# Elimination beside loads on Trainium2: loads in order of use, the modulation in two parts, a signed root row, and side work on new slots

## The chip, the cores and the metric

The kernel runs on the eight cores of one Trainium2 chip, each with its own copy of the weights and its own rows of the input; the cores don't exchange data. The time is device microseconds of the slowest core. A profiled execution is read on its slowest core, here core 6. Engines are called PE (matmul), DVE (vector), ACT (scalar), POOL (GpSimd) and SP (the engine that issues the plain DMAs).

## The reference, cut to what matters

Two layers on x of shape (2, 1024, 288), with a condition vector of 288 per batch:

```python
U, _ = qr(P)                                  # P is 288 x 64
v = silu(cond) @ W.T + b                      # 2016 angles
R = expm(skew(v))                             # 64 x 64
x = x + ((x @ U) @ R - x @ U) @ U.T
sh_msa, sc_msa, g_msa, sh_mlp, sc_mlp, g_mlp = split(silu(c) @ w_mod + b_mod, 6)
xn = ln(x) * (1 + sc_msa) + sh_msa
q, k, v = heads(xn @ w_qkv + b_qkv)           # 16 heads of 18
o = softmax(ln(q, g_q) @ ln(k, g_k).T * 18 ** -0.5) @ v
x = x + g_msa * (o @ w_proj + b_proj)
h = gelu((ln(x) * (1 + sc_mlp) + sh_mlp) @ w1 + b1)
out = x + g_mlp * (h @ w2 + b2)
```

## The kernel before, in words

Each core computes 256 of the 2048 rows of the output, and keys and values of the 1024 tokens of its batch. The program is written engine by engine, with semaphores; every engine runs its list strictly in order, so the order in the code is the order on the chip.

**Elimination.** U isn't formed. PE builds Z = PᵀP and M, the top 64 x 64 of P, with a second matrix beside each, and DVE eliminates both in eight blocks of eight columns. A block is a `CYCLE` of eleven slots: eight steps, and three slots for the trip of the block through PE. A Z step is `z_pivot` (reciprocal of the diagonal, line 1643), `z_product` (1652) and `z_subtract` (1662). An M step runs `M_LAG` (4) slots later and needs the scaled row of the Z step with the same number: ACT takes the root of each reciprocal (`root`, 718) and scales the row by it (`r_row`, 725); then DVE chooses by the sign of the M diagonal between adding and subtracting that row, in three instructions, `m_positive` (1672), `m_remainder` (1679) and `m_row` (1685), and goes on with `m_reciprocal` (1691), `m_product` (1699) and `m_subtract` (1715). The trip: `z_scale`, PE turns the block's columns (`update_z`, 1082 and 1084), DVE copies the rows (`keep_z_rows`, 1726), PE updates Z (1089), DVE masks the next block (`spread_z`, 1615), PE spreads it over the partitions (`rep_z`, 1069), DVE loads it (`load_z`, 1628), while ACT copies the block's own two columns (`own_z`, 704). M has the same trip one lag later, with `own_m` (712) on ACT. POOL follows with `inverse_rows` for each finished block. When all blocks are done, DVE forms `W_sb` and the rest of the program (rotation, q, k, v, attention from 171 us, projection and MLP from 197 us) can start.

**Side work.** Everything that doesn't need the elimination is written between its steps. On PE, `beside_elimination(b)` is called once per block, after `rep_m(b)` and ahead of `update_z(b)`; `gap(n)` runs n pieces of a generator (12 pieces of the angles, 14 of the coordinates x·P, 14 of the basis times the weights, then the 126 passes of x times w_qkv), placed by `GAPS`; `keep_clock` runs matmuls whose results nobody reads. The matrix exponential takes twelve rounds, each a matmul group on PE and a copy by ACT (`keep_x`). On ACT and DVE, `beside_elimination` is called with a slot number, and hard-coded numbers say which piece of work comes in which slot; in the old code the three trip slots have no number (`BESIDE` is 10), so the old 46 is slot 50 of the chain.

**Loads.** SP issues them: P, cond, w_mod, x transposed, w_qkv, W_fold, the own tokens, then small rows. Then it waits for the modulation rows of the gates and spreads them; waits, and loads w1 and w_proj; waits for the angles, copies them to `fold` and loads w2; spreads the bias rows `cb`; and last writes three rows into w_h and three into x_h ("fix rows"), which the last pass of each x·w_qkv unit needs. The low halves of the split weights are made by POOL with DMAs that add onto the target.

A DVE line of one slot, as an example of the order:

```python
dve.wait_ge(r_row_ok, s + 1)
dve.tensor_tensor(m_rest[:, k:BLK + 1], r_rows[:, b % 2, k, k:BLK + 1], m_blk[:, k, k:BLK + 1], ALU.subtract).then_inc(m_rest_ok, 1)
```

## Time and profile before

| | us |
|---|---|
| time before, median of 3 runs (lowest, highest) | 232.22 (230.0, 237.28) |
| the profiled execution's own time | 232.43 |
| its span on core 6 (the other cores 223.5 to 226.5) | 230.6 |
| busy: PE, DVE, ACT, POOL | 195.8, 154.6, 131.3, 69.2 |

The profiled execution took 232.43, of which 230.6 lie between the first and the last instruction of the slowest core. Busy shares are means over stages with different limits: the elimination ends at 132.4, the attention begins at 171. A row of a timeline gives start, length, engine, source line, operation, what is written from what, and in brackets how long the engine had stood idle before it and what ended that.

### The profile page before, as it was taken

The numbers are of one execution on the slowest core, as the hardware profiler recorded it, in microseconds if no ns is written. First come the engines' busy times: TensorE is split into PE (matmuls) and PEld (weight loads), VectorE is DVE, ScalarE is ACT, GpSimd is POOL, SyncE is SP. The second block draws the span as 40 slices with busy tenths as digits, with TensorE's granted clock in tenths as the row PEclk, the third lists the DMA queues.
The fourth block names the chain that finished last, engine by engine and source line by source line (L and its number), as shares of the span: only waits on it lengthen the run. The fifth ranks groups of instructions, "written<-read, shape, count | busy, mean of one in ns | idle before, by whom it ended". The sixth has DMA issues, their size and how long they took to land.

```text
span 230.6 us, 4799 instructions; the slowest of 8 cores (223.5 to 230.6 us)
## 1 busy us (share of the span) xinstructions
PE 195.8 (85%) x1505; PEld 122.1 (53%) x1505; DVE 154.6 (67%) x799; ACT 131.3 (57%) x362; POOL 69.2 (30%) x160
## 2 busy tenths in 40 slices
PE   0929969999983999989999697997979999877990
PEld 0915747875652455355665364664333342667870
DVE  0693488278887684586878829889888631686921
ACT  2731566099999738952437324575658889404600
POOL 2771066000066913320011104114735345050000
PEclk9985755799999555555555899679999999999997
DMA  1999999978877889913002000000000000000001
GB/s 25 185 232 290 231 224 259 188 82 173 197 231 101 28 40 107 112 19 38 4 1 19 0 3 0 1 0 0 3 3 0 4 1 6 3 0 0 3 27 31
DMA packets 9125, 16.57 MB, mean 72 GB/s; under 512 B 2110, under 2 KB 6887, under 8 KB 8808
## 3 DMA queue, kind: packets, MB, share of 16 engines
q1 hardware_dynamic: 7592, 13.48, 29.5%
q0 software_dynamic: 1504, 2.73, 10.0%
q8 instruction: 14, 0.23, 0.4%
q14 instruction: 15, 0.12, 0.2%
HBM read 12.43 MB, written 0.29 MB: 55 GB/s over the span
## 4 chain that ended last, share of the span: by engine, by line
PE 39%; SPq 22%; DVE 14%; ACT 10%; issue 7%; DMA 4%; POOL 1%; POOLq 0%; ACTq 0%; DVEq 0%
SPq L391 9%; PE ps L1211 8%; SPq L377 5%; DMA a_mod<-in_w 4%; PE ps L1456 4%; PE ps L1600 3%; PE ps L1592 3%; PE ps L1442 2%; PE ps L1257 2%; PE ps L1430 2%; ACT a_prob L1016 2%; SPq L398 2%; DVE a L1882 2%; SPq L375 2%; PE ps L1214 1%
## 5 line engine op out<-in xcount | busy, mean ns | idle before, releaser
L1312 PE MATMUL ps<-ident 128*128 128x128 f32 x230 | 39.5, 327 | 0.0
L1016 ACT ACTIVATE a_prob<-ps 128x1024 f32<-128x1024 f32 x32 | 31.4, 1027 | 10.0 <-PE ps L1442 10.0
L1312 PEld LDWEIGHTS ps<-ident 128*128 128x128 f32 x230 | 34.5, 231 | 4.6 <-issue 3.9
L1211 PE MATMUL ps<-a_wh,a_x 128*128 128x288 f16 x72 | 23.5, 395 | 0.0
L1456 PE MATMUL ps<-a_prob,a_x 128*32 128x256 f32 x256 | 20.2, 391 | 1.0 <-ACT a_prob L1016 1.0
L718 ACT ACTIVATE inv_root<-z_rcp 64x1 f32<-64x1 f32 x64 | 12.4, 194 | 10.8 <-DVE z_rcp L1643 10.5
L725 ACT ACTIVATE r_rows<-z_blk,inv_root 64x9 f32<-64x9 f32 (+3 forms) x64 | 18.1, 286 | 0.0
L729 ACT ACTIVATE a<-ps 128x288 f32<-128x288 f32 (+7 forms) x28 | 10.6, 388 | 9.1 <-PE ps L1214 6.4
L1662 DVE SCALAR_TENSOR_TENSOR z_blk<-z_prod,z_rcp,z_blk 64x63 f32<-64x63 f32 (+6 forms) x56 | 14.5, 258 | 0.9
L1715 DVE SCALAR_TENSOR_TENSOR m_blk<-m_prod,m_rcp,m_blk 64x64 f32<-64x64 f32 (+6 forms) x56 | 14.4, 257 | 0.4
L1442 PE MATMUL ps<-a_mod 64*128 64x256 f16 x128 | 13.7, 273 | 0.7 <-DVE a_mod L1954 0.4
L1211 PE MATMUL ps<-a_wh,a_prob 128*128 128x288 f16 x36 | 14.3, 396 | 0.0
L1672 DVE SCALAR_TENSOR_TENSOR m_pos<-m_blk 64x9 f32<-64x9 f32 (+7 forms) x63 | 10.0, 158 | 4.1 <-ACT m_blk L713 3.0
L1652 DVE TENSOR_TENSOR z_prod<-z_blk 64x63 f32<-64x63 f32 (+6 forms) x56 | 11.0, 196 | 1.9 <-ACT z_blk L704 1.9
L1685 DVE SCALAR_TENSOR_TENSOR w_rows<-m_pos,m_rest 64x9 f32<-64x9 f32 (+7 forms) x63 | 10.1, 160 | 2.2
L1211 PEld LDWEIGHTS ps<-a_wh,a_x 128*128 128x128 f16 x72 | 8.3, 122 | 5.2 <-issue 1.1
L1726 DVE COPY z_rows<-ps 8x192 f32<-8x192 f32 x7 | 2.4, 343 | 12.6 <-PE ps L1084 12.6
L547 POOL TENSOR_TENSOR inv_sq<-inv_root 64x8 f32<-64x8 f32 x8 | 3.1, 388 | 25.4 <-ACT inv_root L718 25.3
L1643 DVE RECIPROCAL z_rcp<-z_blk 64x1 f32<-64x1 f32 x64 | 9.7, 152 | 1.1
L1691 DVE RECIPROCAL m_rcp<-w_rows 64x1 f32<-64x1 f32 x63 | 9.5, 151 | 1.1
L1112 PE MATMUL ps<-a_mod,silu 96*32 96x288 f32 x36 | 6.2, 687 | 4.8 <-DMA a_mod<-in_w_mod 4.8
L1699 DVE TENSOR_TENSOR m_prod<-m_blk,w_rows 64x64 f32<-64x64 f32 (+6 forms) x56 | 10.2, 182 | 0.0
(335 smaller groups left out, 467.9 us busy)
## 6 DMA issues: line engine op xcount, KB each, us to landing
a_prob<-in_W_fold SPq DMA_DIRECT2D x1, 2304.0 KB, 26.7
a_mod<-in_w_mod SPq DMA_DIRECT2D x1, 1944.0 KB, 13.1
a_prob<-in_w SPq DMA_DIRECT2D x1, 1296.0 KB, 6.3
a_x<-in_x_own SPq DMA_DIRECT2D x1, 1152.0 KB, 35.4
a_mod<-in_w SPq DMA_DIRECT2D x1, 1152.0 KB, 14.4
a_x<-in_x_t SPq DMA_DIRECT2D x1, 1024.0 KB, 15.4
a_w<-in_w_qkv SPq DMA_DIRECT2D x1, 864.0 KB
a_w<-a_prob POOLq DMA_DIRECT2D x3, 216.0 KB, 6.2
```

The source lines that it names most:

```text
L377: sp.dma_start(to[REM * g:REM * g + REM, 2, :], src[2 * P128:H, :]).then_inc(signal, 16)
L391: sp.dma_start(Pt_two[D * r:D * r + D, :], P_t).then_inc(rows_loaded, 16)
L718: act.activation(inv_root[:, s:s + 1], z_rcp[:, s:s + 1], ACT.Sqrt).then_inc(z_root, 1)
L725: act.activation(r_rows[:, b % 2, k, k:BLK + 1], z_blk[:, b % Z_SLOTS, k, k:BLK + 1], ACT.Copy, scale=inv_root[:, s:s + 1]).then_inc(r_row ...
L1016: act.activation(prob[:, n % SLOTS, :], ps[:, slot:slot + 2, :].rearrange("p a q -> p (a q)"), ACT.Exp, scale=HD ** -0.5).then_inc(exp_don ...
L1211: pe.matmul(to, xs[:, c, tokens], w[:, c, cols], start=(pas == 0), stop=False)
L1312: pe.matmul(ps[:, bank, 0:P128], ident[:, :], ident[:, :], start=True, stop=True)
L1442: mm = pe.matmul(ps[:, 2 * (n % 2) + e, OWN * h:OWN * h + OWN], k_op[rows, 2 * u + h, tile(t)], q_op[rows, 2 * u + h, :], start=True, stop ...
L1456: mm = pe.matmul(ps[32 * h:32 * h + 32, 4 + u // 2, OWN * (u % 2):OWN * (u % 2) + OWN], v_op[:, t, HG * u + h, :], prob[:, n % SLOTS, at:a ...
L1652: dve.tensor_tensor(z_prod[:, 0:n, 0:n + 2], blk[:, k + 1:BLK, k:k + 1].broadcast_to([D, n, n + 2]), blk[:, k:k + 1, k + 1:BLK + 2].broadc ...
L1662: dve.scalar_tensor_tensor(out=rest, in0=z_prod[:, 0:n, 0:n + 2], scalar=z_rcp[:, s:s + 1], in1=rest, op0=ALU.mult, op1=ALU.subtract, reve ...
L1715: dve.scalar_tensor_tensor(out=rest, in0=m_prod[:, 0:n, 0:n], scalar=m_rcp[:, s:s + 1], in1=rest, op0=ALU.mult, op1=ALU.subtract, reverse1 ...
```

## The change

- *Loads.* SP loads the first two of six column blocks of w_mod (SH_MSA, SC_MSA), then w_qkv, x transposed and the own tokens, then the other four blocks under a semaphore of their own, then W_fold and the small rows. The six fix rows are issued next, each group behind its wait, then w1 and w_proj (behind the second modulation product), fold, w2, the gate rows and the bias rows.
- *Modulation in two parts.* PE makes the two early blocks in its block 0 and their columns at once, the four late ones in block 3 and their columns in block 4. ACT's `keep_mod` becomes `keep_mod` in slot 6 and `keep_late_mod` in slot 33; DVE's column sums stand in slots 6 and 50.
- *Signed root row.* ACT takes roots of the Z diagonal in two halves per block (`half_roots`) and of the reciprocals once per block (`inverse_roots`); 64 single roots and 64 row scalings are gone. DVE joins the sign bit of the M diagonal to the root with two integer operations in one instruction (`m_sign`) and forms the row as M row times signed root plus Z row. An M step has one DVE instruction less. `own_z` moves from ACT to DVE, `z_product` to the end of the slot before, `M_LAG` from 4 to 5.
- *Another arena.* The late modulation rows and the bias rows lie in the arena of the head squares, so ACT's first copy of an x·w_qkv unit no longer waits for the gate and bias loads.
- *New slots.* Side work of ACT and DVE has new slot numbers, all of them slots of the chain; PE's gaps, rounds and idle matmuls are set anew (idle matmuls in the elimination from 80 to 15, pieces run in gaps from 118 to 128). POOL adds the low weights and low x ahead of the fold step, and the low w1, w_proj and w2 later.

```diff
-M_LAG = 4
+M_LAG = 5
+HALF = BLK // 2
...
 CHAIN_SLOTS = CYCLE * BLOCKS + M_LAG
-WEIGHT_SLOTS = (33, 34, 35, 36, 37, 39, 41, 48, 49, 52)
-EXPM_SLOTS = (46, 47, 50, 55, 56, 57, 60, 65, 66, 70, 75, 76)
+MODROW_AT, CENTRED_AT, SHIFT_AT = 6, 6, 6
+WEIGHTS_AT = (8, 8, 8, 8, 8, 9)
+HIGH_X_AT = (13, 18, 23, 25, 26, 27)
+WSUMS_AT, BIAS_AT, LATE_MOD_AT = 19, 30, 33
+TOKENS_AT = (14, 14, 16, 16, 16, 18, 21, 23)
+Z0_AT, MEANS_AT, ANGLES_AT = (41, 47), 30, 45
+PT_AT, PW_AT, HIGH_PW_AT, LOW_AT, SKEW_AT = 38, (50, 64, 74), 77, 48, 50
+SCALE_SLOTS = (47, 48, 48, 51, 52, 54, 55, 55, 64, 66)
+EXPM_SLOTS = (50, 53, 59, 59, 63, 66, 68, 70, 79, 80, 83, 84)
+COLUMNS_AT, WEIGHT_SUM_AT, LATE_COLUMNS_AT, LOW_MEANS_AT, GAINS_AT = 6, (7, 8, 9), 50, 36, 46
...
-CHAIN_IDLE = ((7, 0, 1, 5, 3, 1, 2), (4, 14, 2, 1, 3, 1, 3), (4, 10, 0, 1, 3, 0, 0), (0, 10, 0, 4, 0, 0, 1)) + ((0, 0, 0, 0, 0, 0, 0),) * 4
...
+GAPS = ((0, 0, 0, 0, 0, 0),
+        (0, 0, 0, 0, 0, 0),
+        (0, 1, 3, 3, 0, 1),
+        (3, 1, 1, 2, 4, 1),
+        (0, 1, 0, 2, 1, 2),
+        (1, 4, 2, 1, 1, 3),
+        (3, 2, 1, 2, 2, 1),
+        (3, 0, 0, 4, 5, 2))
+ROUNDS_BESIDE, ROUNDS_IN_TRIP, ROUND_GAPS = (0, 0, 0, 0, 2, 3, 2, 2), (0, 0, 0, 0, 1, 1, 1, 0), (4, 8, 3, 5, 2, 5, 7, 13)
+BEFORE_ROUNDS = (0, 0, 0, 10, 0, 0, 4, 0)
+CHAIN_IDLE = ((1, 0, 0, 0, 2, 0, 0),
+              (1, 9, 2, 0, 0, 0, 0),
+              (0, 0, 0, 0, 0, 0, 0),
+              (0, 0, 0, 0, 0, 0, 0),
...
@@ -380,13 +407,15 @@
             sp.dma_start(P_top[:, :], P[0:D, :]).then_inc(p_loaded, 16)
             sp.dma_start(cond_sb[:, :, 0], cond_t).then_inc(cond_loaded, 16)
             sp.dma_start(bm_cols[:, :, :], b_mod_cols).then_inc(mod_loaded, 16)
-            sp.dma_start(w_mod_sb, w_mod.rearrange("(c p) n -> p c n", p=KC)).then_inc(mod_loaded, 16)
-            three(xT, x_t, xt_loaded)
+            wm, early = w_mod.rearrange("(c p) n -> p c n", p=KC), 2 * H
+            sp.dma_start(w_mod_sb[:, :, 0:early], wm[:, :, 0:early]).then_inc(mod_loaded, 16)
             three(wqkv, w_qkv, wqkv_loaded)
             sp.dma_start(wqkv[BIAS_ROW:BIAS_ROW + 1, 2, :], b_qkv.partition_broadcast(1)).then_inc(wqkv_loaded, 16)
+            three(xT, x_t, xt_loaded)
+            sp.dma_start(x_tok, x_own.rearrange("(t p) f -> p t f", p=P128)).then_inc(x_loaded, 16)
+            sp.dma_start(w_mod_sb[:, :, early:6 * H], wm[:, :, early:6 * H]).then_inc(late_mod_loaded, 16)
             sp.dma_start(Wf, W_fold.rearrange("(c p) n -> p c n", p=KC)).then_inc(wf_loaded, 16)
             sp.dma_start(bf[:, :], b_fold).then_inc(wf_loaded, 16)
-            sp.dma_start(x_tok, x_own.rearrange("(t p) f -> p t f", p=P128)).then_inc(x_loaded, 16)
...
-            sp.wait_ge(cols_psum, 1)
-            three(w1_sb, w1, w1_loaded)
-            three(w_proj_sb, w_proj, wp_loaded)
-            sp.wait_ge(angles_kept, 1)
-            sp.dma_start(fold[:, :], v_sb[0:97:32, :]).then_inc(fold_loaded, 16)
-            sp.dma_start(w2_sb, w2.rearrange("(m p) n -> p m n", p=P128)).then_inc(w2_loaded, 16)
-            sp.wait_ge(cb_kept, 1)
-            for g in range(3):
-                sp.dma_start(cb[:, H * g:H * g + H], cb_rows[32 * g:32 * g + 1, :].unsqueeze(1).broadcast_to([1, P128, H])).then_inc(cb_loaded, 16)
             sp.wait_ge(wsums_step, 3)
             for r, part in enumerate((0, 1, 0)):
                 sp.dma_start(w_h[REM3 + r:REM3 + r + 1, 2, :], sum_hl[0:65:32, part, :]).then_inc(fix_loaded, 16)
             sp.wait_ge(mrow_step, 2)
             for r, part in enumerate((0, 0, 1)):
                 sp.dma_start(x_h[REM3 + r:REM3 + r + 1, 2, :], mean_rows[:, part, :]).then_inc(fix_loaded, 16)
+            sp.wait_ge(modrow_psum, 2)
+            three(w1_sb, w1, w1_loaded)
+            three(w_proj_sb, w_proj, wp_loaded)
+            sp.wait_ge(angles_kept, 1)
+            sp.dma_start(fold[:, :], v_sb[0:97:32, :]).then_inc(fold_loaded, 16)
+            sp.dma_start(w2_sb, w2.rearrange("(m p) n -> p m n", p=P128)).then_inc(w2_loaded, 16)
+            sp.wait_ge(mod_kept, 2)
+            for r in range(2):
+                row = D + 32 * r
+                sp.dma_start(gate[:, r, :], late_rows[row:row + 1, 0:H].unsqueeze(1).broadcast_to([1, P128, H])).then_inc(gate_loaded, 16)
+            sp.wait_ge(cb_kept, 1)
+            for g in range(3):
+                sp.dma_start(cb[:, H * g:H * g + H], cb_rows[32 * g:32 * g + 1, :].unsqueeze(1).broadcast_to([1, P128, H])).then_inc(cb_loaded, 16)
...
@@ -579,8 +608,12 @@
             inverse_rows(0)
             for c in range(3):
                 centre_heads(c)
+            inverse_rows(1)
+            low_w()
             low_x()
-            inverse_rows(1)
+            pool.wait_ge(wsums_step, 2)
+            pool.tensor_tensor(sum_hl[:, 1, :], sum_rows[:, :], sum_hl[:, 0, :], ALU.subtract).then_inc(wsums_step, 1)
+            inverse_rows(2)
             pool.wait_ge(fold_loaded, 16)
             pool.wait_ge(wf_loaded, 32)
...
-            def root(s):
-                act.wait_ge(z_rcp_ok, s + 1)
-                act.activation(inv_root[:, s:s + 1], z_rcp[:, s:s + 1], ACT.Sqrt).then_inc(z_root, 1)
-            def r_row(s):
-                b, k = divmod(s, BLK)
-                act.wait_ge(z_root, s + 1)
-                act.wait_ge(z_own, b + 1)
-                act.activation(r_rows[:, b % 2, k, k:BLK + 1], z_blk[:, b % Z_SLOTS, k, k:BLK + 1], ACT.Copy,
-                               scale=inv_root[:, s:s + 1]).then_inc(r_row_ok, 1)
+            def diagonal_of(b):
+                return z_blk[:, b % Z_SLOTS, :, :].rearrange("p a j -> p (a j)")[:, 0:BLK * (BLK + 2):BLK + 3]
+            def half_roots(b, half):
+                cols = slice(HALF * half, HALF * half + HALF)
+                act.wait_ge(z_rcp_ok, BLK * b + HALF * half + HALF)
+                act.wait_ge(z_sub_ok, subs(BLK * b + HALF * half + HALF - 2))
+                wait(act, q_ok, BLK * (b - 1))
+                act.activation(roots[:, b % 2, cols], diagonal_of(b)[:, cols], ACT.Sqrt).then_inc(roots_ok, 1)
+            def inverse_roots(b):
+                cols = slice(BLK * b, BLK * b + BLK)
+                act.wait_ge(z_rcp_ok, BLK * b + BLK)
+                act.activation(inv_root[:, cols], z_rcp[:, cols], ACT.Sqrt).then_inc(z_root, 1)
             def copy(to, src, signal, scale=1.0):
...
                 act.activation(mod_rows[:, 2 * P128:3 * P128].rearrange("p (r f) -> p r f", r=4),
-                               ps[:, 7, 2 * P128:H].unsqueeze(1).broadcast_to([P128, 4, REM]), ACT.Copy).then_inc(mod_kept, 1)
+                               ps[0:D, 7, 2 * P128:H].unsqueeze(1).broadcast_to([D, 4, REM]), ACT.Copy).then_inc(mod_kept, 1)
+            def keep_late_mod():
+                act.wait_ge(modrow_psum, 2)
+                act.activation(late_rows[:, 0:2 * P128], ps[:, 6, 0:2 * P128], ACT.Copy)
...
                 if b == 0:
                     basis_means()
-                    modulation(7, MOD_BLOCKS, cols_psum)
-                elif b == 1:
...
-                elif b == 2:
+                    modulation(7, FIRST_MOD, mod_loaded)
+                    modulation_columns(0)
+                if b == 1:
                     weight_sums()
-                elif b == 3:
+                if b == 2:
                     shifted_bias()
-                else:
-                    if b == 4:
-                        lower_half()
-                        gap(2)
-                        token_means()
-                        skew_matrix()
-                        gap(1)
-                    for n in EXPM_BLOCKS[b - 4]:
-                        expm_round(n)
-                        gap(ROUND_GAPS[b - 4])
-                    if b == 6:
-                        basis_column()
+                if b == 3:
+                    pe.wait_ge(cb_kept, 1)
+                    modulation(6, LAST_MOD, late_mod_loaded)
+                if b == 4:
+                    modulation_columns(1)
+                gap(BEFORE_ROUNDS[b])
+                if b == 2:
+                    token_means()
+                if b == 4:
+                    lower_half()
...
+                    if ROUNDS_IN_TRIP[b]:
+                        expm_round(sum(ROUNDS_BESIDE[:b + 1]) + sum(ROUNDS_IN_TRIP[:b]))
...
             rotate(0)
...
+            def own_z(b):
+                wait(dve, wplus_step, 5 * (b - Z_SLOTS + 1))
+                both = ps[0:D, 0, 0:2 * D].rearrange("p (s c) -> p s c", s=2)[:, :, BLK * b:BLK * b + BLK]
+                dve.tensor_copy(z_blk[:, b % Z_SLOTS, :, BLK:BLK + 2].rearrange("p a s -> p s a"), both).then_inc(z_own, 1)
...
+                b, k = divmod(s, BLK)
                 wait_column(dve, m_loaded, m_sub_ok, s)
+                dve.wait_ge(roots_ok, 2 * b + k // HALF + 1)
+                dve.tensor_scalar(q_signed[:, k:k + 1].bitcast(I32), m_blk[:, k, k:k + 1].bitcast(I32), SIGN_BIT, roots[:, b % 2, k:k + 1].bitcast(I32),
+                                  ALU.bitwise_and, ALU.bitwise_or).then_inc(q_ok, 1)
+            def m_row(s):
+                b, k = divmod(s, BLK)
                 if k == 0:
-                    dve.wait_ge(m_own, s // BLK + 1)
-                row = m_blk[:, k, k:BLK + 1]
-                dve.scalar_tensor_tensor(out=m_pos[:, k:BLK + 1], in0=m_blk[:, k, k:k + 1].broadcast_to([D, BLK + 1 - k]), scalar=0.0, in1=row,
-                                         op0=ALU.is_ge, op1=ALU.mult)
-            def m_remainder(s):
-                b, k = divmod(s, BLK)
-                dve.wait_ge(r_row_ok, s + 1)
-                dve.tensor_tensor(m_rest[:, k:BLK + 1], r_rows[:, b % 2, k, k:BLK + 1], m_blk[:, k, k:BLK + 1], ALU.subtract).then_inc(m_rest_ok, 1)
-            def m_row(s):
-                k = s % BLK
-                dve.wait_ge(m_rest_ok, s + 1)
-                dve.scalar_tensor_tensor(out=w_rows[:, k, k:BLK + 1], in0=m_pos[:, k:BLK + 1], scalar=2.0, in1=m_rest[:, k:BLK + 1],
-                                         op0=ALU.mult, op1=ALU.add).then_inc(m_row_ok, 1)
+                    dve.wait_ge(m_own, b + 1)
+                dve.wait_ge(q_ok, s + 1)
+                dve.scalar_tensor_tensor(out=w_rows[:, k, k:BLK + 1], in0=m_blk[:, k, k:BLK + 1], scalar=q_signed[:, k:k + 1],
+                                         in1=z_blk[:, b % Z_SLOTS, k, k:BLK + 1], op0=ALU.mult, op1=ALU.add).then_inc(m_row_ok, 1)
             def m_reciprocal(s):
...
@@ -1806,24 +1850,24 @@
                 if before is not None and before < D - 1:
                     m_subtract(before)
                 if zs is not None:
-                    z_product(zs)
-                if go:
-                    m_positive(ms)
-                    m_remainder(ms)
-                    m_row(ms)
-                if zs is not None:
                     z_subtract(zs)
                 if go:
-                    m_reciprocal(ms)
-                    m_product(ms)
+                    m_sign(ms)
+                    m_row(ms)
                 if z_trip == 0:
                     keep_z_rows(b)
                 if z_trip == 1:
                     spread_z(b + 1)
+                    own_z(b + 1)
                 if z_trip == 2:
                     load_z(b + 1)
                 if z_step_of(slot + 1) is not None:
                     z_pivot(z_step_of(slot + 1))
+                if go:
+                    m_reciprocal(ms)
+                    m_product(ms)
+                if z_step_of(slot + 1) is not None:
+                    z_product(z_step_of(slot + 1))
```

## Rows read from the trace of the kernel before

**Rows 1.** The page's part 4: the chain that ended last, by engine.

```profile
PE 39%; SPq 22%; DVE 14%; ACT 10%; issue 7%; DMA 4%; POOL 1%; POOLq 0%; ACTq 0%; DVEq 0%
```

**Rows 2.** Stretches by elimination block: length, busy (instructions), clock, DMA share, GB/s.

```profile
7.64:25.56 17.92, 13.16 (x71) 9.66 (x71) 11.36 (x70) 6.39 (x31) 8.32 (x30) 0.73 1.00 250
25.56:46.56 21.00, 18.81 (x114) 14.53 (x118) 14.31 (x84) 10.76 (x34) 7.45 (x13) 0.66 1.04 224
46.56:59.41 12.85, 12.27 (x152) 8.85 (x155) 10.25 (x78) 12.85 (x47) 0.00 (x0) 1.00 0.85 143
59.41:72.03 12.62, 10.84 (x102) 7.12 (x93) 10.96 (x79) 12.54 (x39) 4.84 (x14) 1.00 0.84 196
72.03:90.39 18.36, 15.47 (x64) 7.68 (x65) 12.99 (x84) 11.97 (x43) 10.20 (x16) 0.55 0.78 49
90.39:107.55 17.16, 15.58 (x71) 8.07 (x70) 10.52 (x79) 11.50 (x35) 4.52 (x13) 0.50 0.60 70
107.55:120.45 12.90, 12.90 (x69) 8.16 (x68) 10.42 (x80) 5.26 (x27) 0.99 (x5) 0.50 0.01 3
120.45:132.39 11.94, 10.30 (x57) 6.12 (x55) 10.40 (x78) 6.68 (x28) 1.86 (x6) 0.66 0.14 9
132.39:170.65 38.26, 33.07 (x270) 18.82 (x271) 29.79 (x88) 21.54 (x37) 11.14 (x15) 0.91 0.00 1
```

**Rows 3.** Timeline of DVE: late steps; in brackets idle before, releaser.

```profile
21.40 0.35 DVE L1726 COPY z_rows<-ps 8x192 f32<-8x192 f32 x1 [3.61 <-PE ps L1084]
...
29.41 0.75 DVE L1748 TENSOR_REDUCE w_sum<-a_w 128x32 f32<-128x576 f32 x1 [1.53 <-DMA a_w<-in_b_qkv]
...
44.18 0.34 DVE L1726 COPY z_rows<-ps 8x192 f32<-8x192 f32 x1 [3.87 <-PE ps L1084]
...
88.23 0.34 DVE L1726 COPY z_rows<-ps 8x192 f32<-8x192 f32 x1 [2.23 <-PE ps L1084]
...
98.37 0.16 DVE L1672 SCALAR_TENSOR_TENSOR m_pos<-m_blk 64x9 f32<-64x9 f32 x1 [1.75 <-ACT m_blk L713]
```

**Rows 4.** Timeline of PE: the two modulation calls and the turn to columns.

```profile
17.52 3.11 PE L1112 MATMUL ps<-a_mod,silu 96*32 96x288 f32 x24 [4.76 <-DMA a_mod<-in_w_mod]
...
33.32 3.10 PE L1112 MATMUL ps<-a_mod,silu 96*32 96x288 f32 x12
...
36.34 1.44 PE L1120 MATMUL ps<-ident,a 128*128 128x4 f32 x6
```

**Rows 5.** Timeline of DVE: one M step of the last block.

```profile
129.29 0.16 DVE L1672 SCALAR_TENSOR_TENSOR m_pos<-m_blk 64x5 f32<-64x5 f32 x1
129.37 0.15 DVE L1679 TENSOR_TENSOR m_rest<-r_rows,m_blk 64x5 f32<-64x5 f32 x1
...
130.27 0.16 DVE L1672 SCALAR_TENSOR_TENSOR m_pos<-m_blk 64x4 f32<-64x4 f32 x1
```

**Rows 6.** The page's part 5: a group of ACT.

```profile
L725 ACT ACTIVATE r_rows<-z_blk,inv_root 64x9 f32<-64x9 f32 (+3 forms) x64 | 18.1, 286 | 0.0
```

**Rows 7.** Timeline of POOL: centring of one weight chunk, arrival of fold.

```profile
30.67 1.17 POOL L533 TENSOR_TENSOR a_w<-a_w,w_sum 128x576 f32<-128x576 f32 x1
...
65.09 0.31 POOL L587 TENSOR_TENSOR fold_b<-fold,bf 32x64 f32<-32x64 f32 x1 [25.12 <-DMA fold<-a]
```

**Rows 8.** Timeline of ACT: a weight copy, a token sum, the first w1 copy.

```profile
46.77 1.00 ACT L805 ACTIVATE a_wh<-a_w,neg_scale 128x864 f16<-128x864 f32 x1
...
53.55 0.43 ACT L754 ACTIVATE a<-a_x 128x288 f32<-128x288 f32 x1
...
63.90 1.16 ACT L873 ACTIVATE w_h<-a_mod 128x1152 f16<-128x1152 f32 x1
```

**Rows 9.** Timeline of SP's DMA issues: w1, and the six fix rows.

```profile
45.31 2.57 SPq L375 DMA_DIRECT2D a_mod<-in_w  x1
...
76.90 11.14 SPq L418 DMA_DIRECT2D a_wh<-a  x3
...
88.08 5.64 SPq L421 DMA_DIRECT2D a_x<-a  x3
```

258 lines of the change are left out of this document (130 added, 128 removed).

## The prediction

> **What bounds the kernel now.** I read the chain that ended last first: PE 39%, SP's queue 22%, DVE 14% [rows 1]. No engine owns it, and SP's part is the issue of loads in the first 54 us, so the place to look is the stage that waits for loads. That is the elimination: eight blocks of eight Z steps and eight M steps on DVE, with a trip through PE after each block. Cutting the span at the load_z copies gives the second view: blocks of 17.92, 21.00, 12.85, 12.62, 18.36, 17.16, 12.90 and 11.94 us, 124.75 together, from 7.64 to 132.39 [rows 2]. The reader is to see two kinds of block: clean ones near 12.6, and four that are 4.5 to 8.4 too long, some 24 us in all. Behind the elimination nothing is cut by the change but a few matmuls, so its gain has to be found here.
>
> The third view, DVE's timeline, tells what ended last in the long blocks [rows 3]. In blocks 0 and 1 the copy of the turned Z rows waits 3.61 and 3.87 for PE; PE had stood 4.76 for w_mod and then needed 3.11 for the modulation [rows 4]. Block 1 also waits 1.53 for the last w_qkv load and spends three weight sums of 0.75. In block 4 the copy waits 2.23 for PE, in block 5 the first M step waits 1.75 for ACT. In all of these DVE runs its list in order, so a wait in the M half stops the Z half.
>
> **The parts of the change.** *Signed root.* An M step loses one of two DVE instructions that start 0.08 apart (129.29, 129.37); the step takes 0.98 (to 130.27) [rows 5]. 63 steps by 0.08 is 5.0 us. The integer sign operation is not in the old trace; below I bound it by the same 0.08 saved (it costs what m_rest cost, 0.15) and by nothing saved, if two chained operations cost as much as three; I take 0.08, the row of the same tile. Against it: eight own_z copies move from ACT to DVE; one costs between 0.08, the spacing above, and 0.35, the z_rows copy [rows 3], so 0.6 to 2.8, and for a tile of 16 columns I take 1.0, and the larger lag adds one M slot at the end, 0.9. Net 3.1, so a clean block goes from 12.6 to about 12.1, and to 12.4 at the low PE clock: the blocks at granted clock 1.00 took 12.85 and 12.62, one at 0.50 took 12.90 [rows 2].
>
> *ACT relief.* 64 row scalings, 18.1 us [rows 6], and as many single roots leave ACT; 24 short roots come. That is worth nothing by itself, as ACT was seldom last, but it lets ACT's side work end earlier.
>
> *Block 0.* The early third of w_mod is 0.66 MB of the first 0.75; the first 2.1 MB landed by 17.5, so it should land near 11 and no longer be last. PE reaches the modulation at about 11 (in the old run it stood ready at 12.76, and ACT's copies of P now come ahead of any root). Two column blocks cost 3.10, as much as four, 3.11, since the blocks run beside each other [rows 4]. Then ACT's copy (an estimate, 0.6) and the columns, 1.44 [rows 4], so DVE gets them at 16.3, while it would be through slot 6 at about 13. Here the change adds a wait: DVE's column sum now stands in slot 6, and the Z and M steps of slot 7 are queued behind it. Price 3.2. The three weight sums, 2.25, move here from block 1. w_qkv is inside the first 1.95 MB, landing near 17, when the first sum wants it. Sum: 13.0, 3.3, four slots of 1.1 and 0.5 of trip in the first 2.25 gives load_z at 23.9, a block of 16.3 instead of 17.92.
>
> *Block 1.* POOL centres the chunks at about 1.5 each (1.17 and a small product [rows 7]) from 19 on; ACT follows with eight weight copies, 1.00 each and a little overlapped [rows 8], to 27.9; then one x half (1.0), the block's first half of roots, two token sums (0.9 each from passes of 0.43 [rows 8]) and only then own_m(1), at 31.3. DVE wants it in slot 16, at 28.8. A wait of 2.5 takes the place of the 3.87, the 1.53 and the sums: 14.6 instead of 21.00.
>
> *Block 2.* Clean, 12.4, and 0.6 for W_fold: with 224 to 250 GB/s [rows 2] its last byte is 8.2 MB deep and lands near 43, bf behind it, and PE asks at about 47. Sum 13.0; up to 2 more if bf comes last.
>
> *Block 3.* The new cost of the split. ACT's copy of the late modulation is put in slot 33, but PE makes that product only behind rep_m(3), which waits for slot 36. Behind ACT's wait stand half_roots(3,0) and own_m(3), which DVE wants in slot 38. PE then owes ten short pieces and three more before it turns Z. At full clock the product takes 1.55 (half of 3.10) and the block 15, at half clock 3.1 and 17.7; most idle matmuls are gone (15 in the constants against 80), so either may be. I take 16 against 12.62.
>
> *Block 4.* fold is issued behind w1 and w_proj, then POOL, PE and ACT pass lower half, skew matrix and two rounds of the exponential back and forth before Z is turned; ACT does three w1 copies (1.16 each [rows 8]) in between. I count ACT's keep_low at 75, keep_skew at 79 and the turn at 82.5, where DVE would be ready at 78: 3.1 late on a clean 12.4, so 15.5 instead of 18.36. fold's old wait, 25.12 of POOL [rows 7], goes, but nothing waited behind POOL.
>
> *Blocks 5 to 7.* w_proj and the first w2 part fall into one slot, eight copies and by those of [rows 8] some 5.6 us of ACT, but own_m(5) is wanted only four slots later: 13.3, 12.8 and 12.3, the last with its extra slot.
>
> Sum: 16.3, 14.6, 13.0, 16.0, 15.5, 13.3, 12.8 and 12.3 are 113.8 instead of 124.75, 11.0 less. *Behind the chain* 48 input passes are left before and 38 after (counted in the gap lists); ten at 0.12 (33.07 us for 270 [rows 2]) are 1.2. The bias arena, the gate rows and the later cb rows cost nothing: they are wanted first behind the elimination, which hides them, and are issued by about 75; without that cover they would cost between nothing and the 18.6 that w1 took from issue to use [rows 8, 9]. The profiled execution took 232.43 (span 230.6); the median shown is 232.22, the same within 0.1%. 232.4 less 12.2 is 220.
>
> On the clock, the rows show PE at 1.00 in blocks 2 and 3 with many idle matmuls and at 0.50 in blocks 5 and 6 [rows 2]. The Trainium skill, TensorE: Matmul & The Clock Gate, Part 1, says that the throttled state is the default and that activity releases it. That speaks against dropping the idle matmuls: by it block 3 is the 17.7 one and the time 222; by the full clock it would be 219.
>
> **Rivals.** *All covers hold.* Block 0 comes to 15.3 and the seven others to 12.3, since ACT's side work has the room of [rows 6] and every slot is later than its load. 101.4 for the chain, 23.4 less, and 1.2: 208. For it: blocks 2, 3 and 6 were that clean before. Against it: the slot 6 and slot 33 waits are in the order of the code and can't vanish.
>
> *The new waits stand at their upper ends.* x_own late by 2 at own_m(1), bf late by 2, block 3 at 17.7, block 4 as long as before (18.36): 8.6 more, 229.
>
> *Slower: SP's queue holds w1 back.* The six fix rows, and the wait for slot 36's mean rows, now stand ahead of w1. Those six took 11.14 and 5.64 to issue while POOL's adding transfers were in flight [rows 9], and low_x will be in flight. From 48.5 that gives 59.6, and 65.2 for w1's issue; w1's 18.6 more give 83.8. ACT reaches its first w1 copy in slot 47, at about 71, and keep_low, the skew matrix and two rounds are queued behind: 12.5 and more, block 4 at 28, with the w2 copies pushed into own_m(5), another 2. Time 235. It decides from w1's landing at 71 on; at 83 the gain is gone. Against it: in the old order w1 shared the engines with W_fold's tail and x_own, here it follows them.
>
> **How the numbers follow.** The forecast, 220 with its own range 213 to 227, has 0.53; all covers 0.20; upper ends 0.17; w1 0.10. A measurement of this kernel tells about 2% from no change, so faster means below 227.6, slower above 236.9. Faster: 0.53, 0.20 and a tenth of the third, 0.75; the rest of the third and some of w1, 0.18; slower 0.07. The range, 207 to 231, takes in the first three and leaves out w1.
>
> **What would show it.** Block 0 near 16 with DVE waiting for PE's columns in slot 6; no 4.76 wait of PE for w_mod; block 1 with one wait of some 2.5 for ACT's m_blk copy; block 3 with ACT waiting for the late modulation; block 4 for the expm rounds; the m_sign line with 63 instructions near 0.15, and M steps of 0.90. Wrong if w1's first copy is preceded by a long wait of ACT, if M steps still take 0.98, or if blocks 3 and 4 are both clean.

## The result, and the profile after

The changed kernel takes 236.19 us (median of 4 runs, 235.62 to 236.79), the one before 233.81 (median of 4 with the run that was shown, 230.0 to 237.28): ratio 1.022, 95% interval 1.0126 to 1.0314. Some executions of each kernel are in a slower state of the chip: medians are over all executions and ratios over the fast ones alone, so a ratio can differ from that of the medians. The changed kernel is slower, by 1.3 to 3.1%; 220 was forecast, with 231 as the upper end. The profiled execution took 236.25, its span on core 5 is 234.4.

The windows from one load_z copy to the next, of the changed kernel, and last the stretch behind the elimination; they answer to [rows 2] (columns as there: busy time of the engines, granted clock, DMA share, GB/s):

```profile
7.32:26.41 19.09, 10.55 (x44) 6.56 (x44) 14.21 (x64) 9.26 (x24) 12.68 (x36) 1.00 1.02 263
26.41:42.73 16.32, 12.33 (x64) 8.03 (x64) 10.29 (x71) 13.79 (x48) 3.00 (x8) 1.00 1.03 222
42.73:55.67 12.94, 8.21 (x78) 4.07 (x82) 11.66 (x72) 3.57 (x11) 3.41 (x8) 0.69 0.73 100
55.67:71.06 15.39, 12.75 (x123) 6.46 (x123) 10.47 (x72) 3.25 (x12) 0.00 (x0) 0.70 0.30 84
71.06:91.16 20.10, 14.47 (x63) 8.04 (x63) 11.81 (x79) 14.09 (x27) 7.79 (x18) 0.51 0.86 137
91.16:107.02 15.86, 15.09 (x72) 8.48 (x71) 10.30 (x71) 8.81 (x21) 7.52 (x15) 0.50 0.66 77
107.02:121.09 14.07, 12.10 (x79) 7.40 (x77) 10.20 (x72) 5.73 (x17) 2.48 (x7) 0.68 0.26 33
121.09:134.15 13.06, 9.36 (x54) 5.54 (x52) 11.31 (x76) 3.12 (x13) 1.19 (x6) 0.74 0.13 8
134.15:234.40 100.25, 88.17 (x801) 51.44 (x801) 62.64 (x176) 50.46 (x78) 27.81 (x41) 0.89 0.02 5
```

The chain takes 126.83 instead of 124.75 (forecast 113.8). Against the forecast the blocks are off by +2.8, +1.7, -0.1, -0.6, +4.6, +2.6, +1.3 and +0.8, 13.0 in sum, rounding aside; the stretch behind is 2.0 longer where 1.2 less was forecast, 3.2 more. That is the whole 16. Blocks 2 and 3 came out as forecast, block 1 is 4.7 shorter than before, block 0 1.2 longer.

These are the slowest cores, and in the kernel before the slowest core was unlike the others. Its block 1 took 21.00, that of the other seven cores of the same execution 15.2 to 19.2, and their chains 118.3 to 122.8 instead of 124.75. In the changed kernel the chains of all eight cores take 125.5 to 128.7. Between the medians of the eight cores the chain is 5.7 longer (121.4, 127.1), most of it in block 6 (12.3, 16.1) and block 7 (11.2, 13.1).

VectorE's timeline, the instructions that waited or were long (start, duration, line, shapes; in brackets the idle time before and its releaser); it answers to [rows 3]:

```profile
17.48 0.17 DVE L1787 TENSOR_TENSOR mod_cols<-ps,bm_cols 128x6 f32<-128x6 f32 x1 [3.83 <-PE ps L1142]
...
20.61 0.90 DVE L1730 TENSOR_TENSOR m_prod<-m_blk,w_rows 64x25 f32<-64x25 f32 x1
...
22.60 1.22 DVE L1716 SCALAR_TENSOR_TENSOR w_rows<-m_blk,q_signed,z_blk 64x5 f32<-64x5 f32 x1
...
25.26 1.22 DVE L1716 SCALAR_TENSOR_TENSOR w_rows<-m_blk,q_signed,z_blk 64x4 f32<-64x4 f32 x1
...
40.29 0.34 DVE L1757 COPY z_rows<-ps 8x192 f32<-8x192 f32 x1 [4.70 <-PE ps L1105]
...
64.76 0.20 DVE L1707 TENSOR_SCALAR q_signed<-m_blk,roots 64x1 int32<-64x1 int32 x1 [3.45 <-ACT roots L742]
...
77.47 0.22 DVE L1646 TENSOR_TENSOR m_mask<-ps,ident 64x64 f32<-64x64 f32 x1 [1.70 <-PE ps L1123]
...
88.22 0.34 DVE L1757 COPY z_rows<-ps 8x192 f32<-8x192 f32 x1 [5.39 <-PE ps L1105]
```

The waits of 3.83 (block 0) and 3.45 (block 3) are two that the prediction named; that of 5.39 (block 4) for TensorE it put at 3.1. The 4.70 of block 1 it did not name: it had the old 3.87 of that place gone. In blocks 5 and 6 the same copy waits 3.77 and 2.19, before it was 1.87 and 1.07. The three long instructions of block 0 are no waits by the profile: instructions of the same kind and nearly the same shape take 0.16 to 0.22. All eight cores have these three, at 0.81 to 1.08, 1.22 and 1.22. GpSimd's timeline beside them:

```profile
20.31 1.16 POOL L562 TENSOR_TENSOR a_w<-a_w,w_sum 128x576 f32<-128x576 f32 x1
...
22.64 1.16 POOL L562 TENSOR_TENSOR a_w<-a_w,w_sum 128x576 f32<-128x576 f32 x1
...
25.30 1.16 POOL L562 TENSOR_TENSOR a_w<-a_w,w_sum 97x576 f32<-97x576 f32 x1
```

Each long instruction ends within 0.04 of the end of one of these. One M step of the last block, from one sign to the next, answers to [rows 5]:

```profile
131.96 0.20 DVE L1707 TENSOR_SCALAR q_signed<-m_blk,roots 64x1 int32<-64x1 int32 x1
132.20 0.22 DVE L1716 SCALAR_TENSOR_TENSOR w_rows<-m_blk,q_signed,z_blk 64x4 f32<-64x4 f32 x1
...
132.96 0.20 DVE L1707 TENSOR_SCALAR q_signed<-m_blk,roots 64x1 int32<-64x1 int32 x1
```

The step takes 1.00. The step of the same size before took 0.97 (130.27 to 131.24). Two instructions that start 0.24 apart, with 0.25 to the next, took the place of three that started 0.08 and 0.19 apart, with 0.19 to the next: 0.49 for 0.46.

### The profile page after: what moved, and what is told of

It reads as the page before. It is cut to its first block, busy times and chain, and to the rows that moved or that the text cites. A ratio compares the mean times of both kernels' runs of the same rounds, so it can differ in the third digit from the quotient of the medians.

```text
span 234.4 us, 4398 instructions; the slowest of 8 cores (229.1 to 234.4 us)
## 1 busy us (share of the span) xinstructions
PE 185.4 (79%) x1381; PEld 108.0 (46%) x1381; DVE 153.4 (65%) x745; ACT 113.7 (49%) x251; POOL 68.6 (29%) x160
## 4 chain that ended last, share of the span: by engine, by line
PE 52%; DVE 30%; issue 5%; ACT 5%; DMA 3%; SPq 1%; POOL 1%; POOLq 0%; ACTq 0%; DVEq 0%
PE ps L1233 8%; DVE w_rows L1716 5%; PE ps L1486 4%; PE ps L1336 3%; DMA a_mod<-in_w_mod 3%; DVE m_blk L1746 3%; DVE q_signed L1707 3%; PE ps L1631 3%; PE ps L1133 3%; PE ps L1623 3%; PE ps L1472 2%; DVE z_blk L1699 2%; PE ps L1460 2%; PE ps L1282 2%; ACT a_prob L1037 2%
## 5 line engine op out<-in xcount | busy, mean ns | idle before, releaser
L750 ACT ACTIVATE a<-ps 128x288 f32<-128x288 f32 (+6 forms) x26 | 9.9, 392 | 18.5 <-PE ps L1236 15.6
L1716 DVE SCALAR_TENSOR_TENSOR w_rows<-m_blk,q_signed,z_blk 64x9 f32<-64x9 f32 (+7 forms) x63 | 16.9, 268 | 2.8
L1336 PE MATMUL ps<-ident 128*128 128x128 f32 x100 | 18.1, 339 | 0.0
L1336 PEld LDWEIGHTS ps<-ident 128*128 128x128 f32 x100 | 15.9, 242 | 2.6 <-issue 2.2
L1707 DVE TENSOR_SCALAR q_signed<-m_blk,roots 64x1 int32<-64x1 int32 x63 | 12.7, 202 | 4.6 <-ACT roots L742 3.5
L1116 PE MATMUL ps<-ident,w_rows 64*8 64x64 f32 x14 | 2.7, 292 | 14.2 <-DVE w_rows L1716 14.2
L1699 DVE SCALAR_TENSOR_TENSOR z_blk<-z_prod,z_rcp,z_blk 64x63 f32<-64x63 f32 (+6 forms) x56 | 13.1, 235 | 0.2
L742 ACT ACTIVATE roots<-z_blk 64x4 f32<-64x4 f32 x16 | 3.2, 201 | 19.4 <-DVE z_rcp L1680 19.4
L1689 DVE TENSOR_TENSOR z_prod<-z_blk 64x63 f32<-64x63 f32 (+6 forms) x56 | 9.4, 167 | 0.0
L679 POOL TENSOR_TENSOR a_x<-tv,rstd 128x288 f32<-128x288 f32 x8 | 5.3, 666 | 12.3 <-DVE tv L1935 12.3
```

The lines of the kernel that those rows point to most:

```text
L750: act.activation(to, src, ACT.Copy, scale=scale).then_inc(signal, 1)
L1336: pe.matmul(ps[:, bank, 0:P128], ident[:, :], ident[:, :], start=True, stop=True)
L1699: dve.scalar_tensor_tensor(out=rest, in0=z_prod[:, 0:n, 0:n + 2], scalar=z_rcp[:, s:s + 1], in1=rest, op0=ALU.mult, op1=ALU.subtract, reve ...
L1707: dve.tensor_scalar(q_signed[:, k:k + 1].bitcast(I32), m_blk[:, k, k:k + 1].bitcast(I32), SIGN_BIT, roots[:, b % 2, k:k + 1].bitcast(I32), ...
L1716: dve.scalar_tensor_tensor(out=w_rows[:, k, k:BLK + 1], in0=m_blk[:, k, k:BLK + 1], scalar=q_signed[:, k:k + 1], in1=z_blk[:, b % Z_SLOTS, ...
```

## Experiments on blocks 0 and 1

Each ratio is against executions of the kernel before that ran beside the experiment; the blocks are those of the slowest core in each run's own profile, where no other core is named.

**The nine idle matmuls.** `CHAIN_IDLE[1]`: `(1, 9, 2, 0, 0, 0, 0)` becomes `(1, 0, 2, 0, 0, 0, 0)`.

> Theory 1, the nine idle matmuls of block 1 stand on the path: they run from 35.30 to 39.51 between the weight sums and the turn of Z, while the vector engine waits 4.70 for that turn. Without them block 1 goes from 16.32 to about 12.1, and the time from 236.2 to about 232. Theory 2, they keep the clock: without them blocks 2 and 3, at a granted 0.69 and 0.70, fall to 0.5 and get 1 to 3 us longer, and the time stays at 234 to 236.

232.73, ratio 1.0053 (1.0012 to 1.0095). Block 1 is 12.58, and the wait of 4.70 is gone:

```profile
37.05 0.35 DVE L1757 COPY z_rows<-ps 8x192 f32<-8x192 f32 x1 [0.55 <-PE ps L1105]
```

Blocks 2 and 3 were 13.50 and 16.39, 0.6 and 1.0 longer; in a later run without the nine they were 12.55 and 15.53, and on other cores of the changed kernel itself they go up to 13.53 and 16.35, so this isn't their price. Theory 1: 3.7 of the loss lay here.

**Sums ahead of the columns.** `WEIGHT_SUM_AT`: `(7, 8, 9)` becomes `(5, 5, 5)`.

> The three weight sums stand in slot 5, ahead of the modulation columns, instead of in slots 7 to 9. Theory 1: the weights have landed by about 14, so the sums (0.73 each, 2.2 together) lie inside the wait of 3.83 for the columns: block 0 goes from 19.09 to about 16.9, the time by 2.2. Theory 2: the weights land only near 17.5; then the sums push the columns back by as much as they saved, and block 0 stays within 0.5.

235.59, block 0 19.93. The sums wait for the last small load of w_qkv, until 17.41:

```profile
17.41 2.07 DVE L1779 TENSOR_REDUCE w_sum<-a_w 128x32 f32<-128x576 f32 x3 [4.78 <-DMA a_w<-in_b_qkv]
```

Theory 2, with block 0 0.8 longer rather than within 0.5: the prediction's "near 17" for w_qkv was right, and slot 5 is too early for the sums.

**Centring one head of 32.** `wq` and `w_sum` in `centre_heads` cut to their first head.

> Leaves out part of the computation: GpSimd's centring takes only the first of the 32 heads of each chunk instead of all (the weights of the others stay uncentred), so each of its three big operations of 1.16 is nearly nothing. Theory 1: GpSimd's operation holds up VectorE, as the three long vector instructions of block 0 (0.90, 1.22, 1.22 where their likes take 0.16, 0.22, 0.21) begin within it each time; they become short, and block 0 goes from 19.09 to about 16.3. Theory 2: the loads that write at 263 GB/s in that stretch make them long; then they stay, and block 0 stays within 0.5.

Block 0 is 15.50, with a wait of 2.86 for the columns, and VectorE's likes of the three long instructions are 0.15, 0.28 and 0.27, though the loads write at 275 GB/s there. So GpSimd holds VectorE up: 0.75, 0.94 and 0.95 more on the three, 2.6. The rest of the 3.6 is the wait, 1.0 shorter. Block 0 is 15.2 to 16.1 on all eight cores of this run, 17.9 to 20.0 on those of the changed kernel. (The Trainium skill, SBUF — State Buffer, Who interferes with whom, says that one port pair is shared by VectorE and GpSimd under an exclusive lock, and that loads use other ports; the trace agrees with both: 1.22 for 0.22 beside GpSimd's 1.16, and 0.28 beside loads at 275 GB/s.) The time of this single run, 231.68, isn't compared.

## Experiments on the signed row

**The old three instructions.** The signed row alone undone: a root and a scaled row per step on ScalarE, `m_positive`, `m_remainder` and `m_row` as before.

> The changed kernel with the signed row alone undone: root and scaled row per step on ScalarE again, three vector instructions per M step again. Theory 1, the two new instructions cost as much as the three old ones and a little more, since each takes an operand of one column per partition (202 and 218 where the old ones took 150 to 160): the M steps of the last block go from 1.03 to about 0.98, the last block from 13.06 to about 12.5, and the time by 2 to 4 down. Theory 2, as predicted: an M step of the old kind is 0.08 longer, so 63 of them cost 5.0, the last block goes to 13.7 and the time up by 4 to 5.

241.19, ratio 1.0416 (1.0249 to 1.0584), some 5 us above the changed kernel; the chains of its eight cores take 129.0 to 134.2, for 125.5 to 128.7. Its M step, of the same size:

```profile
137.87 0.16 DVE L1709 SCALAR_TENSOR_TENSOR m_pos<-m_blk 64x4 f32<-64x4 f32 x1
...
138.84 0.15 DVE L1709 SCALAR_TENSOR_TENSOR m_pos<-m_blk 64x3 f32<-64x3 f32 x1
```

0.97, so theory 1 holds for the step, and the time goes the way of theory 2 for another reason: ScalarE has its 64 scalings back, VectorE waits 2.02, 4.34 and 1.23 for the M columns of blocks 1, 3 and 5, and block 7 is 14.96, with 2.14 of waiting for TensorE's turn of M. The relief of ScalarE, priced at nothing, is worth more in these slots than the row loses.

**Sign with two tensors.**

```diff
-dve.tensor_scalar(q_signed, m_blk[k, k], SIGN_BIT, roots[k], ALU.bitwise_and, ALU.bitwise_or)
+dve.scalar_tensor_tensor(out=q_signed, in0=m_blk[k, k], scalar=SIGN_BIT, in1=roots[k], op0=ALU.bitwise_and, op1=ALU.bitwise_or)
```

> The sign is set by the form with two tensor operands (the sign bit as constant, the root as second tensor) instead of the form with the root as a one-column scalar; nothing else changes. Theory 1, the one-column scalar operand costs some 0.05: the instruction goes from 202 to about 155 ns, the M step from 1.03 to 0.98, 63 steps by 3, the time to about 233. Theory 2, integer operations on one column cost 0.20 in any form: no change within 0.5.

235.16, ratio 1.016 (0.9999 to 1.032). The instruction takes 150 instead of 202, the step of the same size 0.95:

```profile
131.46 0.15 DVE L1707 SCALAR_TENSOR_TENSOR q_signed<-m_blk,roots 64x1 int32<-64x1 int32 x1
...
132.41 0.15 DVE L1707 SCALAR_TENSOR_TENSOR q_signed<-m_blk,roots 64x1 int32<-64x1 int32 x1
```

Theory 1 for the price: 0.05 goes to a one-column operand. Of the 3 us some 1 shows in the time, which the two intervals don't tell apart. The copies of the turned rows wait longer in blocks 3 to 6, 15.5 for 11.6; most of that, 2.4, is block 6, where the granted clock is 0.57 for 0.68.

**Both.** The base of the later runs: no nine idle matmuls, sign with two tensors.

> The nine idle matmuls gone and the sign set with two tensor operands; the base of the three beside it. Theory 1: the blocks that VectorE itself bounds (0, 1, 2 and 7) get 0.4 shorter each than without the nine idle matmuls alone, 231 in all. Theory 2, from block 3 on TensorE is last and takes back whatever VectorE wins: 232 to 233.

229.71, ratio 0.9932 (0.9885 to 0.9978): faster than the changed kernel, and than the kernel before by 0.7%, which is under the 2% that the prediction calls a difference. Blocks 16.89, 13.05, 12.55, 15.53, 19.31, 15.68, 16.01 and 12.64, chain 121.66. Against the run without the idle matmuls, blocks 2 and 7 are 0.95 and 0.49 shorter (0.4 was expected) and block 0 2.65, of which 1.27 is a shorter wait for the columns; block 1 is 0.47 longer, since VectorE now waits 1.06 for ScalarE. Blocks 5 and 6 are 1.8 longer each, at a granted 0.50 and 0.57 for 0.66 and 0.76. That is the clock and not the edit: in the one execution of the changed kernel, block 5 takes 13.89 on core 1 at 0.66, 14.93 on core 6 at 0.60 and 15.86 on core 5 at 0.50, and TensorE is busy for 12.56, 13.96 and 15.09 of it.

## Experiments on blocks 3 to 6

**Late modulation in slot 37.** `LATE_MOD_AT`: 33 becomes 37.

> The copy of the late modulation stands in slot 37 instead of 33, behind the block's own M columns and first roots. Theory 1, as predicted for block 3: the wait of 3.45 for the roots is the cost, so block 3 goes from 15.39 to about 12.4 and the time by 3. Theory 2: TensorE's own order is as late, since it turns Z at 68.22 behind the product and thirteen pieces, whatever ScalarE does; the wait moves to the copy of the turned rows, block 3 stays within 0.5 of 15.39 and the time within 0.5.

236.81, block 3 16.17. The wait for the roots is gone, and TensorE is as late:

```profile
69.55 0.35 DVE L1757 COPY z_rows<-ps 8x192 f32<-8x192 f32 x1 [4.49 <-PE ps L1105]
```

**Pieces of block 3 behind its turn.** On the base, with the slot above: `BEFORE_ROUNDS[3]` 10 becomes 3, `GAPS[3]` becomes `(0, 1, 1, 12, 4, 1)`.

> As the base, and in block 3 ten of the short pieces that TensorE had between the late modulation and the turn of Z stand behind the turn, with ScalarE's copy of the late modulation in slot 37. Theory 1, both together were the cost of block 3 (either alone leaves the other last): block 3 goes from 16.4 to about 13, and the time by 3 below the base. Theory 2: the pieces are needed for what follows, block 4 takes back what block 3 wins, and the time stays within 1 of the base.

230.70, ratio 0.9911 (0.9852 to 0.9969). With the same move, the kernel with both moves (below) has block 3 at 12.44, as forecast for a clean one, and block 4 at 22.03: VectorE waits 3.44 there for the M turn behind the moved pieces. Theory 2. The pieces alone, without slot 37, were not run.

**ScalarE's copies later.** `SCALE_SLOTS` 47 to 66 becomes 54 to 75.

> ScalarE's copies of w1, w_proj and w2 move from slots 47 to 66 to slots 54 to 75. Theory 1, in block 4 the skew copy (83.40, though TensorE had its matrix at 81.98) and the second round's copy (86.79) stand behind w1 copies of 1.15: without them the turn of Z comes about 2.5 earlier and block 4 goes from 20.10 to about 17.6, the time by 2 to 2.5 at most. Theory 2: TensorE's own list at a granted clock of 0.51 is what is late in block 4; the wait shrinks by less than 1, and what is won is lost to the copies in blocks 5 and 6.

238.94. Block 4 gains 0.96, blocks 5, 6 and 7 lose 0.7, 0.9 and 2.6. Theory 2.

**Short pieces out of blocks 4 and 5.** On the base: `ROUND_GAPS` 2, 5, 7, 13 becomes 0, 3, 7, 16, the two gaps around `skew_matrix` go.

> As the base, with seven short pieces taken out of TensorE's list between the M turn and the Z turn of block 4 and six out of block 5's, six of them put into block 7 and seven left for behind the chain; the copies that go with them move to match. Theory 1, TensorE's list is the bound there: 0.5 a piece, block 4 goes from 19.5 to about 16.5 and block 5 from 14 to about 12.7, seven passes behind the chain cost 1 to 1.5, the time is 2.5 to 4 below the base. Theory 2, the trips between TensorE and ScalarE for the matrix exponential are the bound: TensorE waits instead, blocks 4 and 5 stay within 1, and the time is 1 above the base.

231.45; block 4 18.09, block 5 16.62. The wait of block 4 falls by 1.4, not by 3.5, since TensorE now waits for ScalarE. First TensorE, then ScalarE, of this run:

```profile
78.81 0.47 PE L1286 MATMUL ps<-a_expm 64*64 64x64 f32 x2 [2.17 <-ACT a_expm L878]
```

```profile
75.28 1.15 ACT L750 ACTIVATE a_mod<-a_mod 128x1152 f32<-128x1152 f32 x1
76.33 1.15 ACT L896 ACTIVATE w_h<-a_mod 128x1152 f16<-128x1152 f32 x1
77.39 1.15 ACT L750 ACTIVATE w_l<-a_mod 128x1152 f16<-128x1152 f32 x1
78.44 0.31 ACT L878 ACTIVATE a_expm<-ps 64x64 f32<-64x64 f32 x2
```

The skew copy stands behind three w1 copies. So pieces on one engine and copies on the other run side by side, and each hides a part of what the other costs. With the move of block 3 as well:

> The base with both moves, that of block 3 and that of blocks 4 and 5. By the first theories together some 225 to 226, below both kernels; by the second ones 232.

229.49, ratio 0.994 (0.9889 to 0.999): on the slowest core the blocks shift and the chain, 121.35, doesn't. On all its cores it takes 115.0 to 121.8, for 120.7 to 123.7 in the base; the median is 2.4 shorter.

**Both covers of block 4 taken away**, then the late columns too (`modulation_columns(1)` behind `rep_z(5)`), then copies and columns with the pieces left in. `SCALE_SLOTS` is `(47, 53, 53, 56, 57, 58, 60, 64, 70, 75)`.

> As the kernel with the pieces of blocks 4 and 5 taken out, and five of ScalarE's w1 copies behind the block's two rounds (slots 53 to 58). Theory 1, pieces and copies hide each other: block 4 goes from 18.1 to about 16 (the wait of 2.17 for the skew copy goes), the time 2 below. Theory 2, something else is last: block 4 stays above 17.5.

> As the one before, and TensorE's product for the late columns (1.44) behind the turn of Z instead of ahead of the lower half. Theory 1: it stands on the same path, block 4 goes to about 14.5, the time another 1.4 down. Theory 2: the fold that arrives behind w1 is then last (it is added at about 76.6 in the changed kernel), so block 4 gains less than 0.5 by it.

> Copies and columns moved as before, the short pieces left where the change has them. Theory 1, pieces and copies hide each other: block 4 gains the 1.44 of the columns and under 1 by the copies, from 19.3 to 17 to 17.5. Theory 2, the pieces cost nothing of their own: block 4 comes as low as in the run with all three.

| base with | wait in block 4 | block 4 | blocks 4 to 6 | time |
|---|---|---|---|---|
| nothing more | 5.80 | 19.31 | 51.00 | 229.71 |
| pieces out | 4.42 | 18.09 | 49.53 | 231.45 |
| pieces out, copies later | 2.66 | 17.96 | 50.50 | 230.73 |
| these and columns later | 1.51 | 16.59 | 50.40 | 229.83 |
| copies and columns later | 3.54 | 18.60 | 51.00 | 229.33 |

All but 1.5 of block 4's wait is made of these three. Its length follows less, since VectorE, waiting no more, now runs into GpSimd's gate sum, which in the changed kernel lay mostly inside the wait. VectorE, then GpSimd, of the run with all three:

```profile
79.90 0.35 DVE L1755 COPY z_rows<-ps 8x192 f32<-8x192 f32 x1 [1.51 <-PE ps L1105]
80.24 1.04 DVE L1728 TENSOR_TENSOR m_prod<-m_blk,w_rows 64x25 f32<-64x25 f32 x1
81.32 0.83 DVE L1744 SCALAR_TENSOR_TENSOR m_blk<-m_prod,m_rcp,m_blk 64x25 f32<-64x25 f32 x1
```

```profile
79.84 1.40 POOL L636 TENSOR_TENSOR gate<-gate,gate_b 128x576 f32<-128x576 f32 x1 [6.25 <-DMA gate<-a_sq]
81.33 0.79 POOL L638 TENSOR_TENSOR gate_bias<-gate,b_row 128x288 f32<-128x288 f32 x1
```

On four of the other cores block 4 is 14.7 to 15.4, and GpSimd's gate sum falls into block 5. On the slowest cores the sum of blocks 4 to 6 stays between 49.5 and 51.0 whatever block 4 wins. On the other seven of the run with all three it is 47.7 to 49.0, where the base has 49.6 to 51.5: between the medians of the cores some 2 of the 3.6 that block 4 wins reach the end of block 6.

**Fewer input passes in blocks 5 and 6.** On the base: `ROUND_GAPS` 5 and 7 become 2 and 4, `BEFORE_ROUNDS[6]` 4 becomes 0; the left-over passes run behind the chain, and ScalarE's copies of them move with them.

> The base (no nine idle matmuls, sign with two tensors), with nine input passes taken out of the list of block 5 and ten out of block 6's, left for behind the chain. Theory 1, TensorE's list bounds these blocks: a pass starts every 0.22 there, so block 5 goes from 15.7 to about 13.7 and block 6 from 16.0 to about 13.8; behind the chain nineteen passes at 0.13 cost 2.5, so the time is 1 to 2 below the base's 229.7. Theory 2, the rounds' trips bound them: blocks 5 and 6 stay within 0.7, and the time is 2 above the base.

229.82, ratio 0.9843 (0.9739 to 0.9948). Blocks 4 to 6 and the stretch behind, first of the base, then of this run:

```profile
65.70:85.01 19.31, 14.46 (x63) 8.00 (x63) 10.74 (x79) 13.43 (x26) 8.61 (x21) 0.53 0.86 120
85.01:100.69 15.68, 15.10 (x72) 8.50 (x71) 9.91 (x72) 9.44 (x22) 6.68 (x12) 0.50 0.67 76
100.69:116.70 16.01, 14.32 (x78) 8.67 (x77) 9.76 (x72) 5.83 (x17) 2.70 (x7) 0.57 0.23 29
...
129.34:228.50 99.16, 88.18 (x801) 51.42 (x801) 62.60 (x176) 50.54 (x78) 27.80 (x41) 0.89 0.02 5
```

```profile
85.75:99.27 13.52, 12.93 (x63) 7.13 (x62) 9.87 (x71) 9.43 (x21) 5.77 (x11) 0.50 0.67 80
99.27:112.58 13.31, 11.80 (x62) 7.12 (x61) 9.77 (x71) 5.29 (x16) 2.70 (x7) 0.50 0.31 39
...
125.15:228.10 102.95, 90.20 (x820) 53.78 (x820) 62.77 (x176) 52.16 (x81) 28.18 (x41) 0.89 0.02 5
```

Blocks 5 and 6 lose 2.2 and 2.7, as theory 1 says: 0.26 for each of nineteen passes, and block 5 is 13.52 at 0.50 on all eight cores where the base has 15.7 wherever it has 0.50. Behind the chain the same nineteen cost 3.8 on the slowest core, 0.20 each, and the two spans end within 0.4. That core has the longest such stretch of its eight: between the medians of the cores they cost 2.6 (96.95, 99.56), near theory 1's 2.5, and the span is 1.2 shorter (227.1, 225.9). The time shows none of it, 229.82 for 229.71. Joined with the moves of block 4, and of block 3:

> The same, and in block 4 the w1 copies behind the two rounds and the late columns behind the turn. Theory 1: block 4 near 17.5 to 18.5 as before, and what it wins is not taken back, blocks 5 and 6 near 14; 226 to 228. Theory 2: sum of blocks 4 to 6 near 50 again, 230.

> The same, and in block 3 five short pieces behind the turn of Z instead of ahead of it, the copy of the late modulation in slot 37. Theory 1: block 3 from 15.5 to 13.5, block 4 up by 1, 225 to 227. Theory 2, as in the run with ten pieces: block 4 takes all of it back.

230.39 (ratio 0.9895, 0.9795 to 0.9994) and 229.41 (0.9841, 0.9777 to 0.9905); chains of 119.61 and 117.89, spans of 226.9 and 226.8 where the base has 228.5. In the first the blocks go by theory 1 (18.36, 14.99 and 13.30, a sum of 46.65 and not near 50), the time by theory 2. In the second block 3 is 14.68 and block 4 19.81, 1.5 longer, and the time is 2.4 above theory 1's. The last is faster than both kernels, but by the intervals not better than the base.

**Waits filled with idle matmuls.** Without the nine, sixteen others where TensorE waits for VectorE (`CHAIN_IDLE` rows 1 to 4).

> The nine idle matmuls of block 1 are gone, and sixteen others stand where TensorE waits for VectorE anyway (six, two, five and one ahead of the M turns of blocks 1 to 4, two within the Z turn of block 2). Theory 1, the lost clock is the cost: with the waits filled the granted clock of blocks 2 to 4 goes from 0.69, 0.70 and 0.51 to near 1, the late modulation from 3.11 to 1.55, the list of block 4 shortens by 3, and the time is 4 to 6 below the 232.7 that the kernel without the nine took. Theory 2: these few don't change the clock, and the time is 232 to 234.

232.06, ratio 0.9988 (0.9907 to 1.007). The granted clock of blocks 2 to 4 is 0.98, 0.69 and 0.61, the blocks 12.91, 15.71 and 19.32; the base, without the sixteen, has 0.98, 0.69 and 0.53. The late modulation still takes 3.11. Theory 2: these sixteen don't hold the clock through the blocks that need it, and nothing is won.

## Why the prediction was wrong

Two steps failed most: the saving of the signed root, and blocks 4 to 7, which took ScalarE's and VectorE's lists as the bound and never summed TensorE's own at the clock that it had there. Block 5 was put at 13.3; TensorE alone is busy for 15.09 of its 15.86, at a granted 0.50, and was busy for 15.58 of 17.16 before, as [rows 2] has it. With nine passes taken out the block is 13.52. Over blocks 4 to 6 TensorE is busy 41.7 of 50.0 us (43.9 of 48.4 before).

The change also puts 88 passes of the input product into the chain where 78 stood, all 88 into blocks 5 to 7, and the prediction priced these ten only as 1.2 less behind the chain. By the last runs a pass costs 0.26 in blocks 5 and 6 and 0.14 (between medians of the cores) to 0.20 (slowest core) behind, so the ten passes are a net loss of some 1 and not a gain of 1.2.

- *Signed root.* The term was mis-sized: 0.08 saved per step was forecast, 5.0 over 63 steps; measured were 0.03 lost, 1.00 against 0.97, so 1.9 in all, a difference of 6.9. M steps that still take 0.98 were the prediction's own sign of being wrong. The lower bound, nothing saved, was still too kind: the two instructions take 202 and 218 ns where the old ones take 150 to 160. For the sign, the one-column operand was shown to be the cause; for the row, which reads one too, it is likely but was not tried. Where VectorE waits for TensorE anyway, part of the 6.9 does not reach the block. The own_z copies take 0.17 each, 1.3 in all for 1.0.
- *ACT relief.* "Worth nothing": refuted, the kernel with the relief undone is 5 us slower, though its M step is 0.03 shorter.
- *Block 0.* Mechanism right, wait 3.83 for 3.2 (the terms listed add up to 23.5, not 23.9). The early third of w_mod let TensorE go at 12.18, not 11. The 2.6 of GpSimd's centring weren't in the sum, though [rows 7] gave its length; before, two of the three ran beside weight sums, which they left at 0.73 and 0.74, and one held an M product up (1.18 at 33.99).
- *Block 1.* The named wait for ScalarE (2.5) didn't come in the changed kernel: its M columns came at 31.80 for 31.3, but VectorE, with block 0 late, came 2.5 later than forecast. It is 1.69 where centring is cut and 1.06 in the base. Nine idle matmuls on the path were in the diff and not in the sum: they ran 4.21, and without them the block is 12.58. The gain of 6.4 was also sized from the one core with 21.00, where TensorE was busy for 18.81 at a granted 0.66; on core 0 the block took 15.37, at 0.78.
- *Blocks 2 and 3.* Right in time (12.94 and 15.39 for 13.0 and 16.0). In block 2 that is luck: the 0.6 for W_fold isn't there, as TensorE waits for no load in the block, and in its place stand the M steps, each 0.1 longer than forecast. In block 3 the named wait came, but it was one of two causes: ScalarE's slot 33 and TensorE's list end together, so undoing ScalarE's alone gives nothing and undoing both gives 12.44, which block 4 pays back with its 22.03.
- *Block 4.* The path was right and its price wrong. The first copy (`keep_low`) came at 80.07, the skew copy at 83.40 and the turn at 87.38, for 75, 79 and 82.5; some 3.5 of each is that the block began at 71.06 and not at 67.5, where the forecast's blocks put it. But 82.5 against VectorE ready at 78 is 4.5, not 3.1, and from the turn to the copy of its rows there are 0.84 more (87.38 to 88.22): 5.3, measured 5.39. This 5.39 on a clean 12.4, the 1.70 of waiting for TensorE's M product, which was put at nothing, and 0.6 by which GpSimd's gate sum lengthens an M subtraction come near the 20.10.
- *The rival on SP's queue.* It had the issue of w1 right (64.02, forecast 65.2), by luck: the six fix rows took 3.21 and 2.02 to issue and not 11.14 and 5.64, and w1 waited for the late modulation, which ended at 63.96. Its price was wrong: w1 landed 8.3 after its issue, not 18.6, and its first copy at 75.40 waited for no load.
- *Behind the chain.* 2.0 more instead of 1.2 less: the first 21 us run at a granted 0.67, 0.50 and 0.50 where before they had 1.00, 0.95 and 0.56 (three windows of 7.00 each). The price of it shows within the one execution: on cores 0, 2 and 4, which have 1.00 in the first of these windows, the stretch takes 94.4 to 94.6, on the other five, with 0.63 to 0.67, 98.2 to 100.3. Why the clock came back later on these five stays open.

On the clock, block 3 was to be 17.7 at half speed throughout; it took 15.39 at a granted 0.70. The late product took 3.11, the forecast's half-speed figure, and the turn of Z behind it 216 ns, full speed.

## What to carry to other kernels

Price every engine's list in every stage, with the clock that the engine has there: work that moves from behind a chain into it isn't free because another engine was the bound before. Look at the other cores before you size a gain from the slowest one: its longest stage may be that core's alone. When two engines end together, undo both before you call either harmless. An instruction saved is worth what its successors' start distances say, and operand forms change these.

## What the hardware showed unasked

The granted-clock column reads 1.00 in blocks 0 and 1 of the changed kernel, yet a turn of Z (`neg_eye` times `z_scaled`) takes 311 ns in block 0, where block 4 at 0.51 has 308, against 216 in block 3, where it ran at full speed; the nine idle matmuls took 0.47 each. In the run with both moves (blocks 3, and 4 and 5) the column reads 1.00 through block 6, and the turn takes 311 in blocks 4 and 5. Where a trace's column has read nothing but 1.00 so far, the durations are the better reading. And GpSimd's hold on VectorE shows as a longer VectorE instruction (1.22 for 0.22), not as idle time, so the lists of waits miss it.
